# The row loads of a mixture of experts moved to another queue and eight ahead, and part of the shared expert's output moved behind the slot tiles

### What does this kernel compute?

```python
def _moe(x, gate_w, w1, w2, sw1, sw2):          # D 512, H 352, E 16, K 2
    xf = x.reshape(-1, Dx)                       # here 800 rows
    shared = jax.nn.silu(xf @ sw1[0]) @ sw2[0]
    scores = jax.nn.sigmoid(xf @ gate_w.T)
    ...                                          # 2 of 4 groups, then the best 2 experts
    combine = jnp.zeros((N, E)).at[jnp.arange(N)[:, None], ti].add(tw)
    out = shared
    for e in range(E):
        out = out + combine[:, e:e + 1] * (jax.nn.silu(xf @ w1[e]) @ w2[e])
    return out
x = x + jnp.tanh(g_ffn[1]) * _moe(_layernorm(x), ...)
```

### What does the change do?

- Each of the eight weight buffers gets a row buffer of its own (a part of `got`, which is otherwise used only by the final gathers), and SyncE issues the load of the rows of tile k just before its weights, on the same queue and semaphore, once `output(k - 8)` is done. The rows of the first eight tiles are issued as soon as the scatter has landed. GpSimd only stores.
- `turn(k)` waits for rows and weights together.
- Output tiles 0 to 2 of the shared expert stay ahead of the slot tiles; tiles 3 to 6 are made after the last `output`, and added by VectorE after the last copy.

```diff
--- before.py
+++ after.py
@@ -1609,7 +1609,9 @@
     xslot, yslot = env["xslot"], env["yslot"]
     GR, GS = 4, 4
     NM = len(EROWS)
-    NXS, NY, NWB = 3, 4, 8
+
+    EARLY = 3
+    NY, NWB = 4, 8
     U32 = mybir.dt.uint32
     with ExitStack() as ctx:
         def sb(name, shape, dt=F32):
@@ -1628,11 +1630,12 @@
         xn = sb("xn", [128, NT, D])
         xT = sb("xT", [128, KC, TOK])
         hS = sb("hS", [128, NM, TOK])
-        xs = [sb(f"xs{i}", [128, D]) for i in range(NXS)]
         xsT = [sb(f"xsT{i}", [128, KC, 128]) for i in range(2)]
         hT = [sb(f"hT{i}", [128, NM, 128]) for i in range(2)]
         y = [sb(f"y{i}", [128, D]) for i in range(NY)]
+
         got = sb("got", [128, NT, 2, D])
+        xs = [got[:, i // 2, i % 2, :] for i in range(NWB)]
         mv, eps = env["mv_next"][:, 0:NT], sb("eps", [128, 1])
         std, rstd = sb("std", [128, NT, 1]), sb("rstd", [128, NT, 1])
         score, pair = sb("score", [128, NT, NE]), sb("pair", [128, NT * GR, 6])
@@ -1663,7 +1666,6 @@
         logits_full, score_ready = sem("logits_full"), sem("score_s")
         picked_ready, count_full, slot_ready, eid_ready = sem("picked_s"), sem("count_full"), sem("slot_s"), sem("eid_s")
         scattered = sem("scattered")
-        xs_in = [sem(f"xs_in{i}") for i in range(NXS)]
         t_full, t_copied = sem("t_full"), sem("t_copied")
         h_full, h_ready = sem("h_full"), sem("h_s")
         o_full, y_ready = sem("o_full"), sem("y_s")
@@ -1682,13 +1684,21 @@
 
             sp.dma_start(gw[:], gate_wT.rearrange("(c p) n -> p c n", p=128)).then_inc(gw_in, 16)
             load(NE, s1, s2, s_in)
-            for k in range(NE + OVER):
+            def rows(k):
+                sp.dma_start(xs[k % NWB], xslot[128 * k:128 * (k + 1), :]).then_inc(w_in[k % NWB], 16)
+
+            for k in range(NWB):
+                load(k, w1_sb[k], w2_sb[k], w_in[k])
+            sp.wait_ge(scattered, 16 * 2 * NT)
+            for k in range(NWB):
+                rows(k)
+            for k in range(NWB, NE + OVER):
                 b = k % NWB
-                if k >= NWB:
-                    sp.wait_ge(o_full, k - NWB + 1)
                 if k == NE:
                     sp.wait_ge(eid_ready, 1)
                 e = k if k < NE else sp.value_load(eid[0:1, k - NE:k - NE + 1], min_val=0, max_val=NE - 1)
+                sp.wait_ge(o_full, k - NWB + 1)
+                rows(k)
                 load(e, w1_sb[b], w2_sb[b], w_in[b])
             for t in range(NT):
                 sp.wait_ge(added, t + 1)
@@ -1709,20 +1719,9 @@
                 for j in range(2):
                     nc.gpsimd.indirect_dma_start(xslot, bass.IndirectOffsetOnAxis(ap=slot[0:r, NT * j + t:NT * j + t + 1], axis=0),
                                                  xn[0:r, t, :], None).then_inc(scattered, 16)
-            pool.wait_ge(scattered, 16 * 2 * NT)
-
-            def fetch(k):
-                if k >= NXS:
-                    pool.wait_ge(t_full, k - NXS + 1)
-                pool.dma_start(xs[k % NXS][:], xslot[128 * k:128 * (k + 1), :]).then_inc(xs_in[k % NXS], 16)
-
-            for k in range(NXS):
-                fetch(k)
             for k in range(NE + OVER):
                 pool.wait_ge(y_ready, k + 1)
                 pool.dma_start(yslot[128 * k:128 * (k + 1), :], y[k % NY][:]).then_inc(y_out[k % NY], 16)
-                if k + NXS < NE + OVER:
-                    fetch(k + NXS)
             for i in range(NY):
                 pool.wait_ge(y_out[i], 16 * len(range(i, NE + OVER, NY)))
             for t in range(NT):
@@ -1769,7 +1768,9 @@
                 r = TROWS[t]
                 if t == 0:
                     pe.wait_ge(sh_ready, 2 * NM)
-                if t >= 2:
+                if t == EARLY:
+                    pe.wait_ge(y_ready, NE + OVER)
+                elif t >= 2:
                     pe.wait_ge(so_done, t - 1)
                 for m in range(NM):
                     n = EROWS[m]
@@ -1790,16 +1791,15 @@
                 mm.then_inc(count_full, 1)
 
             def turn(k):
-                pe.wait_ge(xs_in[k % NXS], 16 * (k // NXS + 1))
+                pe.wait_ge(w_in[k % NWB], 64 * (k // NWB + 1))
                 if k >= 2:
                     pe.wait_ge(t_copied, k - 1)
                 for c in range(KC):
-                    mm = nc.tensor.transpose(pX[k % 2][:, c * 128:(c + 1) * 128], xs[k % NXS][:, c * 128:(c + 1) * 128], ident[:])
+                    mm = nc.tensor.transpose(pX[k % 2][:, c * 128:(c + 1) * 128], xs[k % NWB][:, c * 128:(c + 1) * 128], ident[:])
                 mm.then_inc(t_full, 1)
 
             def hidden(k):
                 b = k % NWB
-                pe.wait_ge(w_in[b], 48 * (k // NWB + 1))
                 pe.wait_ge(t_copied, k + 1)
                 if k >= 2:
                     pe.wait_ge(h_ready, k - 1)
@@ -1824,9 +1824,9 @@
             shared_hidden(0)
             count()
             shared_hidden(1)
-            for t in range(NT):
+            for t in range(EARLY):
                 shared_out(t)
-            pe.wait_ge(so_done, NT)
+            pe.wait_ge(so_done, EARLY)
             LASTK = NE + OVER
             turn(0)
             turn(1)
@@ -1837,6 +1837,8 @@
                 if k + 1 < LASTK:
                     hidden(k + 1)
                 output(k)
+            for t in range(EARLY, NT):
+                shared_out(t)
 
         @block.scalar
         def _(act):
@@ -1983,16 +1985,21 @@
             op(nc.vector.tensor_scalar(eidf[:], eidf[:], float(NE - 1), None, ALU.min))
             nc.vector.tensor_copy(eid[:], eidf[:]).then_inc(eid_ready, 1)
 
-            for t in range(NT):
+            def add_shared(t):
                 r = TROWS[t]
                 dve.wait_ge(so_full, t + 1)
                 nc.vector.scalar_tensor_tensor(X[0:r, t, :], pO[t % 2][0:r, :], gate[0:r, 3:4], X[0:r, t, :],
                                                ALU.mult, ALU.add).then_inc(so_done, 1)
+
+            for t in range(EARLY):
+                add_shared(t)
             for k in range(NE + OVER):
                 dve.wait_ge(o_full, k + 1)
                 if k >= NY:
                     dve.wait_ge(y_out[k % NY], 16 * (k // NY))
                 nc.vector.tensor_copy(y[k % NY][:], pO[k % 2][:]).then_inc(y_ready, 1)
+            for t in range(EARLY, NT):
+                add_shared(t)
             dve.drain()
             for t in range(NT):
                 r = TROWS[t]
```

### What did one profiled run look like?

The page is one execution under the profiler, slowest core; times in us unless marked ns, Lnnn a source line. Parts: engine busy times, 40 slices in busy tenths (PEclk is TensorE's granted clock), DMA queues, the critical chain, the costliest instruction groups (busy, mean ns, idle before and its releaser), DMA issues. The chain is left out here.

```text
span 2285.6 us, 32043 instructions
## 1 busy us (share of the span) xinstructions
PE 1815.0 (79%) x11311; PEld 1116.7 (49%) x11311; DVE 1204.6 (53%) x2486; ACT 992.4 (43%) x1933; POOL 153.5 (7%) x202
## 2 busy tenths in 40 slices
PE   5999999999999689994688887978898855454463
PEld 2554555555554474552355555646555534343352
DVE  4646456456464536778688877878885400000002
ACT  1434434334334432442488878878986100000000
POOL 0000000000000000000011111111110210000003
PEclk8999999999999799997699999999999877767676
DMA  8000000000000400110400000000000833433313
GB/s 266 14 4 13 17 4 13 17 0 17 17 0 4 180 1 28 37 31 0 175 2 2 2 2 2 1 2 1 1 1 2 283 120 104 138 104 114 128 37 109
DMA packets 48385, 113.74 MB, mean 50 GB/s; under 512 B 5442, under 2 KB 11502, under 8 KB 48270
## 3 DMA queue, kind: packets, MB, share of 16 engines
q1 hardware_dynamic: 41742, 90.87, 12.1%
q0 software_dynamic: 6528, 21.24, 2.6%
HBM read 90.86 MB, written 21.23 MB: 49 GB/s over the span
## 5 line engine op out<-in xcount | busy, mean ns | idle before, releaser
L1468 DVE TENSOR_REDUCE d_mx<-d_pS 128x1 f32<-128x1024 f32 (+1 forms) x300 | 346.7, 1156 | 74.1 <-PE d_pS L1165 67.2
L1165 PE MATMUL d_pS<-K3T,d_Q3T 96*128 96x512 bf16 (+1 forms) x1152 | 316.6, 387 | 72.9 <-DVE d_mx L1468 34.7
L1354 ACT ACTIVATE d_E<-d_pS,d_nm 128x1024 int16<-128x1024 f32 (+1 forms) x300 | 349.4, 1165 | 1.6 <-PE d_pS L1165 1.5
L1995 DVE COPY e_y<-e_pO 128x512 f32<-128x512 f32 x28 | 19.4, 692 | 404.5 <-PE e_pO L1820 404.5
L1362 ACT COPY d_IT<-d_pT 128x512 f32<-128x512 f32 (+1 forms) x300 | 170.4, 568 | 108.1 <-PE d_pT L1209 100.7
L1209 PEld LDWEIGHTS d_pT<-identb,d_I 128*128 128x128 bf16 x2300 | 160.2, 101 | 78.9 <-issue 20.7
L351 ACT ACTIVATE a_P<-a_pS,a_nm,a_qscale 100x461 f32<-100x461 f32 x128 | 94.2, 737 | 229.3 <-DVE a_nm L458 229.2
L1797 PE MATMUL e_pX<-ident,e_xs 128*128 128x128 f32 x112 | 30.4, 428 | 198.3 <-DMA e_xs<-xslot 198.3
L1209 PE MATMUL d_pT<-identb,d_I 128*128 128x128 bf16 x2300 | 185.8, 225 | 1.6 <-DVE d_I L1485 1.0
L1165 PEld LDWEIGHTS d_pS<-K3T,d_Q3T 96*128 96x128 bf16 x1152 | 86.7, 100 | 185.2 <-DVE d_mx L1468 87.8
L1864 ACT COPY e_xsT<-e_pX 128x512 f32<-128x512 f32 x28 | 16.4, 586 | 296.9 <-PE e_pX L1797 296.9
(11 more groups left out here) (310 smaller groups left out, 2864.5 us busy)
## 6 DMA issues: line engine op xcount, KB each, us to landing
e_w<-in_w SPq DMA_DIRECT2D x28, 704.0 KB, 4.4
e_w<-in_w SPq DMA_DIRECT2D x28, 512.0 KB, 5.9
xslot<-d_zero SPq DMA_DIRECT2D x28, 256.0 KB, 7.6
e_xs<-xslot POOLq DMA_DIRECT2D x28, 256.0 KB, 6.5
yslot<-e_y POOLq DMA_DIRECT2D x28, 256.0 KB, 6.3
a_kr<-in_ctxT SPq DMA_DIRECT2D x8, 722.0 KB, 4.1
scratch<-in_ctxF SPq DMA_DIRECT2D x11, 512.0 KB, 3.8
e_w<-in_w SPq DMA_DIRECT2D x28, 192.0 KB, 6.9
```

The lines of the kernel that those rows point to most:

```text
L1165: mm = nc.tensor.matmul(out[:, a:a + n], Q3T[:, i, :], K3T[:, i, key + a:key + a + n], start=True, stop=True)
L1354: nc.scalar.activation(E[:, i % 2, key:key + keys], pE[s][:, 0:keys], ACT.Exp, bias=nm[:, i % 2, 0:1], scale=nm[:, i % 2, 1:2], accum_out= ...
L1468: nc.vector.tensor_reduce(mx[:, first + s:first + s + 1], pM[s][:, 0:PIECE[s][1]], AX, ALU.max)\
```

### How fast was the old version?

| what | us |
|---|---|
| median of 3 executions (2278.54 to 2281.44) | 2280.33 |
| the profiled execution, its own time | 2287.31 |
| its span | 2285.60 |
| start of the mixture of experts in the span | 1773.2 |
| TensorE on the shared expert's seven output tiles | 1811.86 to 1830.29 |
| the last scatter lands | 1830.88 |
| first transposes of a slot tile start | 1834.26 |
| the last slot tile has been copied out (VectorE, L1995) | 2254.91 |
| first and last gather issued (GpSimd, L1731) | 2258.61, 2276.39 |
| the first gathered rows are added (VectorE, L2001) | 2266.19 |

### What was expected?

TensorE was taken to bound the slot tiles at 6.1 us a tile: 171 plus 4 us, 175 instead of 421. So 2280 - 246 + 1, and 3 for imperfect overlap: 2038 us, between 2020 and 2070 in 8 of 10 cases.

### Faster or slower?

Run time went down by 11.3%.

| | before | after |
|---|---|---|
| median of 4 executions, us | 2279.43 (2278.12 to 2281.44) | 2022.69 (2016.87 to 2024.57) |
| ratio, 95% interval | | 0.8869 (0.8849 to 0.8889) |
| span of the profiled execution | 2285.6 | 2019.9 |
| first transposes of a slot tile | 1834.26 | 1828.23 |
| last slot tile copied out | 2254.91 | 1990.61 |

The kernel is 256.7 us faster. Between the two traces the difference is 265.7 us: 258.3 in the slot tiles, 1.4 behind them and 6.0 ahead of them.

The account below looks back on a forecast made before the run.

Parts of the forecast that it names:

- the cycle: Slot tiles before: 17.03 us from row load to row load, the next load standing behind the store; the change cuts it.
- 3 us of allowance: Added to the forecast time for imperfect overlap of rows and weights in the slot tiles: 3 us.
- matmuls, not DMA, set the pace: Slot tiles after the change: TensorE bounds, since twenty loads stand against 28 tiles of matmuls.
- 6.1 us forecast: Time of one slot tile with TensorE at full clock; the stage's tiles take 171 us.
- 4 us forecast: Start of the slot tiles at a low clock, after TensorE idles about 14 us: some 4 us more.
- 175: Whole slot-tile stage after the change, in us, instead of 421; 246 us saved.
- its price of a full-speed tile: Slot tile on TensorE at full clock: 0.60 us, then 5.40 us, about 5.9 us with the overlap of the rows.
- 312 GB/s at most, 6.3 us a tile: DMA engines in the slot tiles: 1.97 MB a tile at 312 GB/s takes 6.3 us, the second remaining bound.
- the eight tiles that the forecast gave the rows: Slot tiles after the change: rows come eight tiles ahead, with no load behind a store.
- The way to slower that the prediction named: Slot tiles: 115 GB/s is this mix's limit, so 17.1 us a tile and an end near 2287 us; slower 0.02.
- nothing gained by taking four tiles out ahead of the slot tiles: Shared expert's moved tiles were hidden behind the scatter, so taking them out there saves nothing.
- at most 1 us lost behind them: Behind the last slot tile: moved shared tiles cost TensorE about 4 x 2.6 us, the kernel at most 1 us.

### Why was the prediction right, and where its sizes were off?

**The main cause.** The kernel was faster because the load of a slot tile's rows no longer stood behind the store of an earlier tile's output. Before, each tile waited for the copy of an output, the store's issue, the load's issue and a DMA of 7 us, and only then could TensorE go on; in the middle of the stage a tile took 17.03 us. With only the place of the load in GpSimd's program moved two tiles earlier, in the kernel before, with its three buffers and on its queue, the kernel took 2020.38 us; with the whole change it took 2022.69 us, and before 2279 to 2283 us. Eight buffers and SyncE's queue were thus one way to break the cycle, and no condition for the gain. The prediction had named the cycle and that it would go, which held; it did not say which part of the change was needed.

The time came out 15 us below the forecast of 2038 us, near the lower end of the range from 2020 to 2070 us, because the sizes missed to the same side: 12.6 us in the slot tiles, 3 us of allowance, and 2.4 us behind them. That makes 18 us in the traces; of the 259.7 us that these show in the two parts together, the medians show 256.7.

**TensorE bounds afterwards.** Forecast was that matmuls, not DMA, set the pace. They did: TensorE was busy 50.00 of 50 us. The term that was mis-sized is the tile: 6.1 us forecast, 5.68 us measured, and 28 x 0.42 = 11.8 us. The forecast added up a timeline row of 0.60 us for the transposes and 5.40 us for the rest, took off 0.1 us for overlap, and then reckoned with 6.1 us, 0.2 us more, without a reason. In a timeline each group overlaps the next by about 0.16 us (0.60, 2.82 and 2.74 us there, 0.44, 2.66 and 2.58 us in the chain of waits of the same work), so 6.00 us held 0.32 us too much, and the 0.2 us were not needed. The chain, which counts no stretch twice, is the view to take such a length from.

**The start at a low clock.** 4 us forecast, after an idle time of about 14 us; measured was an idle time of 15.57 us and a loss of 2.7 us. The first eight transposes took 1.94 us at a granted clock of 0.50, and 0.88 us would have been the full-speed time; the first hidden layer took 4.28 us instead of 2.66. The stage is 3.3 us longer than 28 x 5.68 us, and the last copy by VectorE, 0.70 us, is the rest of that. The forecast's 3 us for imperfect overlap of rows and weights were not needed. The stage came to 162.4 us instead of 175.

**The clock.** In the stretch from 2000 to 2100 us before, TensorE's granted clock was 0.70, between the levels 1.2 GHz (0.50) and 2.4 GHz (1.00). Within a tile it was 0.50 for the four transposes behind a wait of 8.79 us, and 1.00 for the output product. The transposes took 1.11 us, and 0.44 us where the work had not stopped. So closing the gaps gave back 64 us beside the 194.4 us of waiting. Most of that is the clock, but not all: with the row loads issued one step earlier in GpSimd's program, transposes behind a wait of 3.44 us took 0.66 us at a granted clock of 1.00. By this, 0.22 us a tile, an estimated 5.5 of the 64 us, come with any start behind a wait. The forecast had this inside its price of a full-speed tile, and did not show it as a term. The Trainium skill, "TensorE: Matmul & The Clock Gate", section "Part 1: The HAM clock gate", says that the throttled state is the default and that activity releases it; by that rule a cycle of waits is paid for twice, and the trace agrees (8.25 us of matmuls a tile before, 5.68 us after).

**The DMA engines.** Forecast were 312 GB/s at most, 6.3 us a tile, with the eight weight sets loaded ahead as the reason why this would not bound: only twenty tiles' loads run beside the 28 tiles of matmuls. Measured were 339 to 340 GB/s at a busy share of 1.01 to 1.03, and no matmul waited. The reason held: the loads did fall behind, from 7.6 to 11.2 us until the last part of the weights had landed, but over twenty tiles that did not use up their lead. That lead was not the eight tiles that the forecast gave the rows but five, 28 us: a load waits for the output of the tile eight back, and the transposes of tile k follow the output of tile k-3. The way to slower that the prediction named, 115 GB/s as the limit of this mix of reads and writes, was wrong: 115 GB/s was what the waiting kernel asked for. The Trainium skill, "DMA: Bandwidth & Descriptors", section "Issuing engines are not separate DMA queues", says that DMAs run on the same 16 engines whichever engine issues them, and that several issuers only save issue time; the runs agree, as with the row loads issued by GpSimd (345 GB/s over all queues) a tile took the same 5.68 us as with all loads issued by SyncE (340 GB/s).

**The shared expert.** Forecast: nothing gained by taking four tiles out ahead of the slot tiles, and at most 1 us lost behind them. The move alone gave 2280.06 us against 2282.65 us before (ratio 0.9991, interval with 1 in it), and the whole change without the move 2017.63 us. Behind the slot tiles the moved matmuls ran from 1990.66 to 2001.36 us, beside the gathers, and the part from the last copy to the end took 29.3 us, with all seven ahead 29.6 us.

**The rest of the difference.** The slot tiles and the part behind them explain 259.7 us, the medians differ by 256.7. The trace of before is of an execution of 2287.31 us, 8 us above the median. Its mixture of experts began at 1773.2 us, that of after at 1769.3, in the four experiments at 1762.2 to 1768.0, behind code that is the same in all six. From there to the first slot tile it took 61.1 us before and 58.9 us after, in the four experiments 59.7 to 61.1. The 6.0 us by which the slot tiles began earlier are therefore not laid to the change: 3.9 of them lie ahead of any changed line, and the move alone, timed, showed nothing. Where the other 2.1 come from stays open.

### What carries over to other kernels?

Buffers give no lead by themselves: count, in the program of the engine that issues a load, what it waits for ahead of that load, and ask how much work the consumer still has ahead of the step that needs it. Here it was none, with three buffers, and two steps of order were worth as much as five more buffers and another queue. A GB/s figure of a stage that waits says what it asks for, not what it could get; and TensorE's time per tile in such a stage has to be read from a tile without a wait, since its clock falls in the gaps.

### What was not expected of the hardware?

From 1846 to 1950 us after, one tile's 1.97 MB in 5.68 us are 346 GB/s, against a measured 340, and the DMA engines' share was full; yet no matmul waited. The page's medians from issue to landing grew against before, from 4.4 to 7.4 us for the first part of the weights and from 6.9 to 9.8 us for the last:

```profile
e_w<-in_w SPq DMA_DIRECT2D x28, 704.0 KB, 7.4
...
e_got<-xslot SPq DMA_DIRECT2D x28, 256.0 KB, 4.6
yslot<-e_y POOLq DMA_DIRECT2D x28, 256.0 KB, 7.0
...
e_w<-in_w SPq DMA_DIRECT2D x28, 192.0 KB, 9.8
```

They also grew within the stage. From 1840 to 1858 us these two parts took 5.8 and 7.6 us to land, the rows 4.4; from 1927 to 1952 us it was 8.2, 11.2 and 6.8 us. So the DMA engines fell slowly behind TensorE. That cost nothing, because a tile's weights are issued some 28 us ahead of its transposes (those of the last tile from 1948.55, the transposes at 1976.22).

The kernel thus stands near both bounds at once in this stretch, with the DMA engines slightly the slower. How many more tiles, or how much faster a TensorE, it would take until they hold it back was not measured. Before, the weights' traffic had also been part of the cycle itself: the last five loads of rows, with no weights beside them, stood in its chain of waits with 3.12 to 3.28 us, those before them, with weights under way, with 6.00 to 7.14 us.
